# Selective scan: a convolution accumulated in PSUM with its first tap on ScalarE, the state in one pass, and the skip term as diagonal matmuls

## The edit

- `conv`: the projection goes to one of two PSUM banks. ScalarE copies it to `pre`, which now holds two chunks side by side, and then rewrites the bank with the first tap and the bias (an Identity activation with scale and bias). VectorE adds the other three taps, the first two in PSUM, the last into `acc`. The separate history copy of VectorE is gone; for odd chunks ScalarE copies 12 elements a partition out of PSUM instead.
- state: the product with the decay and the addition of the new part, two passes of 256 elements, become four `scalar_tensor_tensor` of 64 elements, one a head.
- skip term: `D x` is no longer scaled and added on GpSimd, but comes from two matmuls of the turned channels with `diag(D)` ahead of the products into the same PSUM bank.
- The two scalings of the tokens on GpSimd are one instruction of 512 elements, over a table `coef` that holds both factors side by side; the input phase writes it in place of `dt` and `w_state`.
- The decay sums are one matmul of 512 columns instead of four of 128, with the operands swapped; the output projection shares a PSUM bank with the output transposes, and both have one semaphore.

The core of the diff:

```diff
...
         proj = sh.big[:].rearrange("p (t d) -> p t d", d=D)
         Wn = sb("Wn", [P, 2, D])
 
-        pX = ps("pX", [P, NB, P])
-        pP = ps("pP", [P, 512])
+        pX = [ps(f"pX{i}", [P, NB, P]) for i in range(2)]
...
                 n, m, _ = item
-                pe.wait_ge(pre_ready, index(item))
+                pe.wait_ge(conv_tap, less(index(item), 1) * HIST)
                 rhs = hT4[:, :, ds(n, 1), :].rearrange("p b c t -> p b (c t)")
-                nc.tensor.matmul(pX[:], sh.W_inT[:, W_CONV + m * P:W_CONV + (m + 1) * P], rhs,
+                nc.tensor.matmul(pX[m % 2][:], sh.W_inT[:, W_CONV + m * P:W_CONV + (m + 1) * P], rhs,
                                  start=True, stop=True).then_inc(xbc_psum, 1)
...
                 pe.wait_ge(ma_ready, q + 1)
                 pe.wait_ge(decay_ready, q)
-                for h in range(SSM_HEADS):
-                    t = nc.tensor.matmul(pD[:, h, :], ma[:, k, h, :], sh.le[:], start=True, stop=True)
-                t.then_inc(decay_psum, 1)
+                nc.tensor.matmul(pD[:], sh.gt[:], ma[:, k, :, :], start=True, stop=True).then_inc(decay_psum, 1)
...
             def back(unit):
                 n, b, s = unit
                 q, k = index(unit), b % 2
                 pe.wait_ge(m_ready, q + 1)
-                pe.wait_ge(xscaled, q * 3 + 1)
+                pe.wait_ge(xscaled, q + 1)
                 pe.wait_ge(y2_ready, q)
                 pe.wait_ge(h_ready, q + 1)
+                for m in range(2):
+                    nc.tensor.matmul(pY[:, 0, 2 * m:2 * m + 2, :], xs[s][:, m, b, :], skip[:, m, :, :], start=(m == 0), stop=False,
+                                     skip_group_check=True)
                 for h in range(SSM_HEADS):
-                    nc.tensor.matmul(pY[:, 0, h, :], M[:, k, h, :], xdt[:, k, h, :], start=True, stop=True)
-                nc.tensor.matmul(pY[:, 1, :, :], xs[s][:, 3, b, :], H[:, b, :, :], start=True,
-                                 stop=True).then_inc(y_psum, 1)
-                pe.wait_ge(xscaled, q * 3 + 2)
+                    nc.tensor.matmul(pY[:, 0, h, :], M[:, k, h, :], xdt[:, k, h, :], start=False, stop=False,
+                                     skip_group_check=True)
+                nc.tensor.matmul(pY[:, 1, :, :], xs[s][:, 3, b, :], H[:, b, :, :], start=False, stop=True,
+                                 skip_group_check=True).then_inc(y_psum, 1)
                 pe.wait_ge(h_ready, q + NB)
                 nc.tensor.matmul(pS[:, 0:D_INNER], xB[:, k, D_INNER:], xw[:, k, :, :], start=True,
                                  stop=True).then_inc(state_psum, 1)
...
+            def outputs(unit):
+
+                turn, project = exists(at(unit, -TURNED)), exists(at(unit, -PROJECTED))
+                q = index(at(unit, -TURNED))
+                k = at(unit, -TURNED)[1] % 2
                 pe.wait_ge(yT_ready, q)
...
+                if project:
+                    pe.wait_ge(proj_ready, less(q, 1))
+                if turn:
+                    pe.wait_ge(y4_ready, q + 1)
+                    for m in range(2):
+                        t = nc.tensor.transpose(pO[:, m * P:(m + 1) * P],
+                                                y4[:, k, 2 * m:2 * m + 2, :].rearrange("p h e -> p (h e)"),
+                                                sh.ident[:])
+                if project:
+                    for m in range(2):
+                        t = nc.tensor.matmul(pO[:, 2 * P:3 * P], yT[:, 1 - k, m * P:(m + 1) * P], Wn[:, m, :],
+                                             start=(m == 0), stop=(m == 1))
+                t.then_inc(out_psum, 1)
...
-                for stage, d in ((back, -BACK), (in_proj, ITEMS_AHEAD), (front, 0), (decays, DECAY_AHEAD),
-                                 (out_transpose, -TURNED), (out_proj, -PROJECTED)):
+                for stage, d in ((back, -BACK), (in_proj, ITEMS_AHEAD), (front, 0), (decays, DECAY_AHEAD)):
...
+                if exists(at(unit, -TURNED)) or exists(at(unit, -PROJECTED)):
+                    outputs(unit)
...
             def pre_copy(item):
-                j, m = index(item), item[1]
+                j, m, odd = index(item), item[1], item[2]
                 act.wait_ge(xbc_psum, j + 1)
-                act.wait_ge(hist_ready, j + 1)
-                nc.scalar.copy(pre[:, m, :, HIST:], pX[:]).then_inc(pre_ready, 1)
+                act.wait_ge(conv_tap, less(j, CONV_CHUNKS - 1) * HIST)
+                if odd:
+                    act.wait_ge(hist_clear, 1)
+                    nc.scalar.copy(pre[:, m, :, 0:HIST], pX[m % 2][:, :, P - HIST:])
+                nc.scalar.copy(pre[:, m, :, HIST + odd * P:HIST + (odd + 1) * P], pX[m % 2][:]).then_inc(pre_ready, 1)
+                act.wait_ge(pre_ready, j + 1)
+                nc.scalar.activation(pX[m % 2][:], pX[m % 2][:], ACT.Identity, scale=sh.conv_w[:, m, TAPS - 1:],
+                                     bias=sh.conv_b[:, m:m + 1]).then_inc(first_tap, 1)
...
-                pre_copy((j // NB, j % NB, 0))
+                pre_copy((j // NB, j % NB, j // NB % 2))
...
             def tap(k):
                 def stage(item):
 
-                    j, m = index(item), item[1]
-                    src = pre[:, m, :, HIST - k:HIST - k + P]
-                    w = sh.conv_w[:, m, TAPS - 1 - k:TAPS - k]
-                    if k == 0:
+                    j, m, odd = index(item), item[1], item[2]
+                    first = HIST - k + odd * P
+                    src = pre[:, m, :, first:first + P]
+                    if k == 1:
                         dve.wait_ge(pre_ready, j + 1)
+                        dve.wait_ge(first_tap, j + 1)
+                    else:
+                        dve.wait_ge(conv_tap, j * HIST + k - 1)
+                    out = pX[m % 2][:]
+                    if k == HIST:
                         dve.wait_ge(xs_ready, less(j, CONV_CHUNKS - 1))
-                        op = nc.vector.tensor_scalar(acc[:, m, :, :], src, w, sh.conv_b[:, m:m + 1], ALU.mult, ALU.add)
-                    else:
-                        dve.wait_ge(conv_tap, j * TAPS + k)
-                        op = nc.vector.scalar_tensor_tensor(acc[:, m, :, :], src, w, acc[:, m, :, :], ALU.mult, ALU.add)
-                    op.then_inc(conv_tap, 1)
+                        out = acc[:, m, :, :]
+                    nc.vector.scalar_tensor_tensor(out, src, sh.conv_w[:, m, TAPS - 1 - k:TAPS - k], pX[m % 2][:], ALU.mult,
+                                                   ALU.add).then_inc(conv_tap, 1)
...
-            def history(item):
-
-                j, m = index(item), item[1]
-                dve.wait_ge(conv_tap, j * TAPS + TAPS)
-                nc.vector.tensor_copy(pre[:, m, :, 0:HIST], pre[:, m, :, P:P + HIST]).then_inc(hist_ready, 1)
-
-            def decayed_state(unit):
-                n, b, _ = unit
-                q, k = index(unit), b % 2
-                dve.wait_ge(h_ready, q + 1)
-                dve.wait_ge(h_ready, less(q, 1) + NB)
-                nc.vector.tensor_tensor(Hd[:, k, :, :], H[:, b, :, :], scalars(sh.exp_last, b, n), ALU.mult).then_inc(hd_ready, 1)
...
...
                 n, b, _ = unit
                 q, k = index(unit), b % 2
                 dve.wait_ge(y_psum, q + 1)
-                dve.wait_ge(hd_ready, q + 1)
+                dve.wait_ge(h_ready, q + 1)
                 dve.wait_ge(state_psum, q + 1)
-                nc.vector.tensor_tensor(H[:, b, :, :], Hd[:, k, :, :], heads(pS[:, 0:D_INNER]), ALU.add).then_inc(h_ready, 1)
+                kept = sh.exp_last[:].rearrange("p (b c) h -> p b c h", b=NB)
+                for h in range(SSM_HEADS):
+                    t = nc.vector.scalar_tensor_tensor(H[:, b, h, :], H[:, b, h, :],
+                                                       kept[:, b, ds(n, 1), h:h + 1].rearrange("p a h -> p (a h)"),
+                                                       heads(pS[:, 0:D_INNER])[:, h, :], ALU.mult, ALU.add)
+                t.then_inc(h_ready, 1)
...
-                for stage, d in ((tap(0), item), (decayed_state, 0), (tap(1), item), (from_state, -BACK), (tap(2), item),
-                                 (next_state, -BACK), (tap(3), item), (output, -BACK), (causal, 0), (history, item),
-                                 (scores, 0)):
+                for stage, d in ((tap(1), item), (from_state, -BACK), (tap(2), item), (next_state, -BACK), (tap(3), item),
+                                 (output, -BACK), (causal, 0), (scores, 0)):
...
-            nc.vector.memset(pre[:, :, :, 0:HIST], 0.0).then_inc(hist_ready, CONV_CHUNKS)
...
+                nc.vector.tensor_tensor(skip[:, m, :, :], sh.ident[:].rearrange("p (h e) -> p h e", h=2),
+                                        spread(sh.Dskip[:, 2 * m:2 * m + 2], HEADDIM), ALU.mult).then_inc(wn_ready, 1)
+            dve.wait_ge(hist_clear, 1)
...
-                for stage in (*(tap(k) for k in range(TAPS)), history):
```

(90 more changed lines are left out.)

## The computation

```python
zxbcdt = einsum('bld,ed->ble', layernorm(x), W_in)     # z 256, xBC 512, dt 4 columns
xBC = silu(causal_depthwise_conv(xBC, conv_w, conv_b)) # 4 taps along the tokens
x, B, C = split(xBC)                                   # 4 heads x 64, state 128, 128
dt = softplus(dt + dt_bias); A = -exp(A_log)
# token by token, for each head:
#   h = h * exp(dt*A) + (dt*x) outer B;   y = h . C
y = ssd_scan(dt, A, x, B, C) + D * x                   # D: one number per head
y = y * silu(z)
y = y * rsqrt(mean(y*y) + 1e-5) * norm_w
x = x + einsum('ble,de->bld', y, W_out)
```

## Baseline

| quantity | before |
|---|---|
| time, median of 3 runs (lowest, highest) | 1464.84 us (1452.68, 1465.88) |
| the profiled execution, its time and its span | 1453.18 us, 1451.4 us |
| mean granted TensorE clock of the span | 0.884 |
| 60 to 290 us, 512-element tap passes of VectorE after the first (94 of them) | 86.5 us |
| 60 to 290 us, idle time of VectorE ahead of the first tap, for ScalarE's SiLU | 10.3 us |
| VectorE busy in 160 to 180 us | 19.48 us |
| PE busy in 160 to 180 us | 16.57 us |
| ScalarE busy in 160 to 180 us | 8.94 us |
| GpSimd busy in 160 to 180 us | 17.00 us |

### Its profile

How to read it: one execution, slowest core, us unless ns; L and a number is a source line. 1 busy time by engine, 2 the same in 40 slices (tenths; PEclk the granted TensorE clock), 3 DMA queues, 4 the chain that set the end, 5 groups by cost and what they waited for, 6 DMA issues and landing times. The chain is left out here.

```text
span 1451.4 us, 34894 instructions
## 1 busy us (share of the span) xinstructions
PE 1149.2 (79%) x9904; PEld 822.2 (57%) x9905; DVE 1052.6 (73%) x2300; ACT 837.2 (58%) x1983; POOL 631.5 (44%) x718
## 2 busy tenths in 40 slices
PE   4667777857599999363699898989998676999990
PEld 3356666745599999232233333333343655999990
DVE  4499999776566667584988898988990465666665
ACT  4454554553366666352178787877888434666660
POOL 0067877832477777102022222222222224777770
PEclk9689999967799999666599999999999787999995
DMA  4000000016011111376112112121110160111116
GB/s 110 0 1 2 0 0 1 1 44 233 17 51 51 52 51 49 96 229 189 26 24 39 36 26 48 25 48 26 26 25 3 44 233 17 51 51 51 51 49 181
DMA packets 81379, 81.92 MB, mean 56 GB/s; under 512 B 15890, under 2 KB 65682, under 8 KB 81270
## 3 DMA queue, kind: packets, MB, share of 16 engines
q1 hardware_dynamic: 67318, 58.50, 14.6%
q0 software_dynamic: 9728, 19.94, 4.6%
q10 hardware_dynamic: 4224, 2.10, 0.5%
HBM read 51.20 MB, written 29.23 MB: 55 GB/s over the span
## 5 line engine op out<-in xcount | busy, mean ns | idle before, releaser
L2063 DVE TENSOR_REDUCE ag_cand<-ag_pM 128x8 f32<-128x1024 f32 (+2 forms) x288 | 339.2, 1221 | 48.4 <-PE ag_pM L1890 22.6
L2019 ACT ACTIVATE ag_Pt<-ag_pS 128x512 f32<-128x512 f32 x576 | 309.3, 601 | 83.9 <-PE ag_pS L1908 78.0
L1882 PE MATMUL ag_pM<-a_k,a_q 48*128 48x128 bf16 (+3 forms) x1152 | 174.3, 292 | 30.4 <-DMA a_k<-qk_parts 18.2
L1908 PE MATMUL ag_pS<-a_q,a_k 51*128 51x512 bf16 (+3 forms) x768 | 188.5, 337 | 10.2 <-issue 9.2
L1948 PE MATMUL ag_pO<-ag_Pt,a_vg 128*32 128x256 f32 (+2 forms) x2304 | 181.1, 398 | 0.4 <-POOL ag_Pt L1837 0.4
L1837 POOL TENSOR_SCALAR_AFFINE_SELECT ag_Pt<-ag_Pt 128x512 f32<-128x512 f32 (+1 forms) x96 | 75.7, 789 | 230.9 <-ACT ag_Pt L2019 229.6
L710 POOL DMA_INDIRECT f_xg<-h_rows,f_source x152 | 147.3, 969 | 61.1 <-issue 32.3
L1908 PEld LDWEIGHTS ag_pS<-a_q,a_k 51*128 51x128 bf16 x768 | 56.6, 95 | 139.1 <-ACT ag_Pt L2019 112.1
L1882 PEld LDWEIGHTS ag_pM<-a_k,a_q 48*128 48x128 bf16 x1152 | 65.2, 98 | 53.6 <-DVE ag_cand L2063 29.4
L1353 DVE SCALAR_TENSOR_TENSOR f2e_act_r<-f2e_pA,f2e_w,f2e_gl 128x128 f32<-128x128 f32 x228 | 66.0, 345 | 35.9 <-ACT f2e_gl L1313 35.8
L1225 POOL DMA_INDIRECT results<-f1e_yb,f_row x76 | 75.4, 993 | 33.5 <-issue 20.4
(11 more groups left out here) (345 smaller groups left out, 2764.5 us busy)
## 6 DMA issues: line engine op xcount, KB each, us to landing
f_W<-in_We SPq DMA_DIRECT2D x8, 1152.0 KB, 10.4
qk_parts<-aq_part SPq DMA_DIRECT2D x16, 384.0 KB, 2.9
a_q<-qk_parts SPq DMA_DIRECT2D x32, 192.0 KB, 3.7
a_k<-qk_parts SPq DMA_DIRECT2D x32, 192.0 KB, 4.3
f_We<-in_We SPq DMA_DIRECT2D x8, 576.0 KB, 11.2
aq_back<-results SPq DMA_DIRECT2D x16, 256.0 KB, 3.1
qk_parts<-aq_part SPq DMA_DIRECT2D x16, 256.0 KB, 3.5
st_back<-results SPq DMA_DIRECT2D x16, 256.0 KB, 5.7
```

The source lines that it names most:

```text
L1882: t = nc.tensor.matmul(pM[p][:, r, at * P:(at + count) * P], q[s][rows, j, qt * P:(qt + 1) * P], k[s][rows, j, first * P:(first + count) * ...
L1908: return nc.tensor.matmul(out[:, at * P:at * P + n], k[s][lanes, j, kt * P:(kt + 1) * P], q[s][lanes, j, tiles.start * P:tiles.stop * P], ...
L2019: nc.scalar.activation(Pt[u % UNIT_SLOTS][:, r, :], pS[slot][:], ACT.Exp, scale=SCALE).then_inc(s_taken, 1)
L2063: nc.vector.tensor_reduce(out, src, AX, ALU.max).then_inc(m_taken, 1)
```

## Expected

VectorE was taken to bound the scan before, a 7.0 us loop over the engines after; +8 us in the steps against -8 us ahead of them gave 1461 us, no change beyond 1%, range 1438 to 1480 us.

## On the chip

The edit hardly moved the run time (+0.35%).

The changed kernel takes 1465.03 us (median of 20 runs, 1460.39 to 1469.06) against 1459.52 us of the kernel before (20 runs, 1452.68 to 1468.47). The ratio is 1.0035 with a 95% interval of 1.0018 to 1.0052: 0.35% slower, small but clear of the noise.

The account below looks back on a forecast made before the run.

Parts of the forecast that it names:

- the loop: Scan step after the change: output products through PE, ScalarE, VectorE and GpSimd to the next products, 7.0 us, binding.
- +8 us in the steps: Scan steps: low PE clock and late SiLUs, no longer hidden by VectorE's work, cost +0.25 us x 32 units.
- -8 us ahead of them: Five convolution items before the first step, paced by VectorE alone: about 4.1 us each before, 2.5 us after.
- skip term of 0.5 us: In the loop: skip matmuls ahead of the output products add about 0.5 us, half of what eight short ones take.
- first tap of 0.6 us: In the loop: ScalarE's first tap between its two copies adds 0.6 us, its wait about 0.1 us more.
- GpSimd's pass, put at 1.3 us: In the loop: output products wait for one GpSimd pass of 512 elements, 1.3 us; half that size was enough before.
- 0.4 us of hand-overs: In the loop: hand-overs between engines, 0.4 us of the 7.0 us sum.
- the relief of a step at 2.3 us: VectorE in a scan step: first tap, history copy and cheaper taps save about 2.3 us, so it no longer binds.
- the premise that VectorE set the pace before: Scan of the kernel before: VectorE nearly always busy and setting the pace, one step taking 6.9 us.

## Review

### Why the prediction was right about the loop and wrong about the outcome

The forecast was 1461 us against 1464.84 us, no change or a hair faster; the kernel came out 0.35% slower. The forecast's two terms, +8 us in the steps and -8 us ahead of them, give no change; the last 4 us down had no term. That 1461 us lies near the measured 1465.03 us is partly luck: the kernel before was taken at 1464.84 us, the median of 3 runs, and the median of 20 was 1459.52 us.

**Main cause of the measured outcome.** The change took work from VectorE, and put work into the loop PE, ScalarE, VectorE and GpSimd, PE, which one unit's output products must go round before the next unit's start. After the change this loop sets the step (with VectorE lightened once more by most of a tap, the changed kernel stayed at ratio 1.0036 to the kernel before). Three pieces of it are costs of the change, each shown by changing it alone, with the same work done: the first tap, 0.75 us on ScalarE ahead of the copy that the next step needs (moved behind it: 1441.03 us, ratio 0.9892); the skip matmuls, issued behind PE's waits though they need neither of the awaited tiles (moved ahead: ratio 0.9925); and the 512-element pass of GpSimd, behind which VectorE's score pass stood, 1.29 us instead of 0.68 (in two passes again: ratio 0.9964). Taken singly they are worth 21, 16 and 10 us; whether they add up was not run. What they ate up is the relief of VectorE, busy for 126.4 instead of 167.1 of 180 us, and of GpSimd, 81.4 instead of 143.4 us; with any one of the three costs taken out, that relief came through and the kernel was faster than before.

**Right: the loop and its length.** The prediction named this loop and gave it 7.0 us at full clock; the trace shows 7.04 us in a step at full clock. It gave +0.25 us for each of 32 steps, +8 us; from the first to the last score pass it was +7.5 us. Its reason for the 0.25 us, a loop that suffers more from a low clock and late SiLUs, was not tested; the granted clock of the steps was higher after the change (0.97 against 0.92). Its skip term of 0.5 us was 0.55 us, the first tap of 0.6 us lengthened the way from ScalarE's copy of the projection to its copy of the turned tokens (xB) by 0.59 us.

**Right in the sum, wrong inside: what ends the step.** The prediction let the products wait for GpSimd's pass, put at 1.3 us, with 0.4 us of hand-overs. The pass took 1.04 us, and VectorE's score pass, held up by it, ended 0.55 us later and was the last. From the end of the copy to xB to PE's next start it was 1.8 us against the 1.7 us of the forecast: two errors cancelled, which is luck.

**Failed: the five items ahead of the first step, -8 us.** The prediction put VectorE's work at 4.1 us an item before the change and 2.5 us after, and took VectorE as the only pace there. (It put the relief of a step at 2.3 us elsewhere; 0.92 us of a tap, 0.49 us of the copy and 3 x 0.24 us of cheaper taps are 2.1 us.) From PE's first projection to the first score pass it was 25.5 us before and 25.3 us after: -0.2 us. Before the change the items were only 3.03 us apart: GpSimd was idle there, the first tap took 0.55 us, the other three 2.33 us together and the history copy 0.17 us; the 0.92 us of a tap and the 0.49 us of a history copy were means over 60 to 290 us, most of it steps in which GpSimd works too. After it they were 2.2 to 3.1 us apart. VectorE's work of 2.3 us was shorter, but it waited for the first tap, and that for a free bank. And the first step waited for the SiLUs, which stand in ScalarE's order behind six copies, now also behind six first taps: their table load went from 71.34 to 72.32 us. From PE's first projection to the end of the SiLUs it was 21.3 us, 19.9 us before, and from there to the first score pass 4.1 us, 5.6 us before: what the first step gained, the first taps on ScalarE had cost. The timeline of the changed kernel:

```profile
63.23 1.55 DVE L572 SCALAR_TENSOR_TENSOR m_pX<-m_pre,m_conv_w,m_pX 128x512 f32<-128x512 f32 x2 [0.50 <-ACT m_pX L491]
...
65.61 2.07 PE L406 MATMUL m_pX<-m_hT,m_W_inT 128*128 128x512 f32 x2 [0.76 <-DVE m_acc L572]
66.36 1.55 DVE L572 SCALAR_TENSOR_TENSOR m_pX<-m_pre,m_conv_w,m_pX 128x512 f32<-128x512 f32 x2 [0.80 <-ACT m_pX L491]
...
72.32 1.28 ACT L499 ACT_TABLE_LOAD   x1
73.61 2.19 ACT L499 ACTIVATE m_xs<-m_acc 128x512 f32<-128x512 f32 x4
74.34 0.75 DVE L572 SCALAR_TENSOR_TENSOR m_acc<-m_pre,m_conv_w,m_pX 128x512 f32<-128x512 f32 x1 [3.52 <-ACT m_xs L499]
```

VectorE waits 0.50, 0.80 and 0.58 us in the last three of five items and 3.52 us for the SiLUs at the end, as it did before (3.57 us).

**Missing: the drain, +4.5 us.** The prediction had no term for it. Behind the last score pass each unit still has to be gated, transposed and projected. From the start of that pass to the last output sum it took 5.9 us, 3.8 us before, and from that sum to the end 6.8 us, 4.4 us before. A part of this is the clock: it stood at 1.00 from 287 us to the end of the scan in the kernel before, and in the changed kernel at 0.75 from 296 to 298 us, 0.50 from 298 to 300 us and 0.50 again from 304 to 307 us. Another part is the change: with the skip matmuls issued ahead of PE's waits, the drain ran at 1.00 throughout and still took 10.1 us against 8.2 us of the kernel before, 4.6 us to the sum and 5.5 us from it:

```profile
279.17 1.18 DVE L588 TENSOR_TENSOR m_M<-m_decay,m_GT 128x512 f32<-128x512 f32 x1
...
283.33 0.41 DVE L616 TENSOR_TENSOR m_y<-m_y,m_pY 128x256 f32<-128x256 f32 x1
...
289.01 0.27 ACT L535 COPY all_big<-m_pO 128x128 f32<-128x128 f32 x1 [0.86 <-PE m_pO L462]
```

So 1.9 of the 4.5 us stay at full clock, 1.1 of them behind the sum, where the shared bank and semaphore make transposes, projection and the two copies of ScalarE take turns. In the changed kernel PE waits for ScalarE in each turn:

```profile
301.33 0.41 PE L457 MATMUL m_pO<-all_ident,m_y 128*128 128x128 f32 x2 [1.07 <-ACT m_yT L517]
...
303.26 0.41 PE L457 MATMUL m_pO<-all_ident,m_y 128*128 128x128 f32 x2 [1.07 <-ACT all_big L535]
...
305.62 1.19 PE L462 MATMUL m_pO<-m_Wn,m_yT 128*128 128x128 f32 x4 [1.35 <-ACT all_big L535]
```

The part of the shared bank was read from the traces and not run by itself; the remaining 2.6 us are the clock and the skip matmuls together.

**Half wrong: the premise that VectorE set the pace before.** It was busy for 170.56 of the 180 us from 84 to 264 us. But part of that was standing for GpSimd (the same tap took 0.78 us with GpSimd idle and up to 1.52 us beside it), and when most of one of its four taps was left out of the kernel before, the time stayed (ratio 0.9991, 0.9958 to 1.0024). With the way over PE and ScalarE shortened by 0.9 us instead, by turning and copying a unit's tokens ahead of the next projection, it gained 0.5%. The two stood nearly level, as far as these two runs show, so neither alone was worth its length.

### What to carry to other kernels

Before work is moved off a busy engine, follow one unit round the loop of engines and ask where in each engine's order the moved work lands: here the same instructions were worth 1.0035 or 0.9892 by the place of one activation. A busy share near 95% does not show a bound where two engines wait for each other's passes; leaving out part of one pass tests it in one run. Means of the steady steps do not price the prologue, where the neighbours are idle, and a pipeline's drain is to be priced by itself, above all when stages come to share a bank.

### What the runs showed of the hardware

- VectorE's passes over two SBUF tiles stretch with GpSimd's: 0.74 us for 512 elements and 1.52 us when GpSimd was in the way. With the second input in PSUM none of the 96 passes of the changed kernel was stretched (the first two taps of VectorE, then the last; least, median and longest time in ns):

```profile
L572 DVE SCALAR_TENSOR_TENSOR m_pX<-m_pre,m_conv_w,m_pX x64: 741/747/756, 58.2 to 265.5; 128x512 f32<-128x512 f32 x64
L572 DVE SCALAR_TENSOR_TENSOR m_acc<-m_pre,m_conv_w,m_pX x32: 737/742/748, 59.7 to 266.9; 128x512 f32<-128x512 f32 x32
```

- Under load, even the 12-element history copy took 0.62 us behind a GpSimd pass, where it took 0.17 us with GpSimd idle:

```profile
66.60 0.17 DVE L573 COPY m_pre<-m_pre 128x12 f32<-128x12 f32 x1
```

- The longer instruction on GpSimd was the dearer one for its neighbour: one pass of 512 elements (1.04 us) is shorter than two of 256 (1.63 us together, 0.61 us each where nothing held them up), and the kernel with the two was 0.7 points faster, with the score pass at 0.89 instead of 1.29 us. That VectorE slips in between the two is the likely reason.
- ScalarE's Identity with scale and bias from PSUM to PSUM took 0.75 us for 512 elements, its plain copy from PSUM to SBUF 0.59 us.
- Four state passes of 64 elements took 0.85 us together, though each shows 0.275 us: they overlap. The two passes of 256 elements that they replaced took 0.93 and 0.41 us on average; the first of them, with both tensors in SBUF, took 0.42 us while GpSimd was idle.
